# Causal attention by pairs of heads on row and column halves of TensorE, issued tile by tile

## What was changed

Two heads of one sequence are one step, eight steps in all. The numbers of the first head stand on partitions 0 to 63, those of the second on 64 to 127; for each product two matmuls of 64 rows are issued one behind the other, one on each row half, into two PSUM banks. The copies to the other half of the partitions go. The scores take four such pairs in place of two full matmuls a head: high keys by low queries, low by high, high by high, and ones by the row of maxima. In the value products the values are the weights (128 rows, 64 columns), the two heads on two column halves, and the probabilities move; the results come out transposed. The column of ones goes: GpSimd adds the probabilities of the tiles, TensorE adds them over partitions with a matrix of ones, VectorE takes reciprocals, which eight transfers a step spread over partitions, and GpSimd multiplies. The transposes at the end go. Work is issued in ten tiles a step (a tile fills up to 512 columns of each of two banks): maxima of the next step, scores of this, and the value products of two tiles earlier.

```diff
-            def score_rows(hd, b, m, first=False):
...
-                elif m >= 2 or not first:
-                    pe.wait_ge(rows_used, n * NM + m - 1)
-                to = sm[m % 2]
...
-                mm = pe.matmul(to[:, 0:cols], query_hh[b][:, P * j:P * (j + 1)], key_hl[b][:, HALF * c:HALF * c + cols], start=True, stop=not on_diag)
-                if on_diag:
-                    mm = pe.matmul(to[:, width - P:width], ident_b[:], mask_b[:], start=False, stop=True)
+            def score_rows(u, m):
+                if m:
+                    pe.wait_ge(rows_used, rows_until(u, m))
...
+                for j, c, width, at in m_tiles[m]:
+                    on_diag, cols = j // 4 == c, max(width, FAST)
+                    for x in range(2):
+                        mm = pe.matmul(sm[x][:, at:at + cols], q_hi[u % 2][heads[x], P * j:P * (j + 1)], k_hi[u % 2][heads[x], HALF * c:HALF * c + cols], start=True, stop=not on_diag)
+                    if on_diag:
+                        for r in range(2):
+                            first = at + width - P + DK * r
+                            for x in range(2):
+                                mm = pe.matmul(sm[x][:, first:first + DK], ahead[r][heads[x], :], ident_b[heads[x], :], start=False, stop=r == 1)
                 mm.then_inc(rows_done, 1)
...
-                pe.matmul(to, key_h1[b][:, keys], query_lm[b][:, queries], start=True, stop=False)
-                mm = pe.matmul(to, key_hl[b][:, keys], query_hh[b][:, queries], start=False, stop=not on_diag)
...
+                if tile >= 2:
+                    pe.wait_ge(probs_ready, probs_until(tile - 1))
...
+                    for x in range(2):
+                        pe.matmul(to[x][:, at - before:at + width], high_k[heads[x], keys], low_q[heads[x], queries], start=True, stop=False)
+                    for x in range(2):
+                        pe.matmul(to[x][:, at - before:at + width], low_k[heads[x], keys], high_q[heads[x], queries], start=False, stop=False)
+                    for x in range(2):
+                        pe.matmul(to[x][:, at - before:at + width], high_k[heads[x], keys], high_q[heads[x], queries], start=False, stop=False)
+                    for x in range(2):
+                        mm = pe.matmul(to[x][:, at - before:at + width], ones_r[heads[x], :], max_row[heads[x], queries], start=False, stop=not on_diag)
...
-                    mm = pe.matmul(pv[half][:, VW * (j % 4):VW * (j % 4 + 1)], p_t[:, at:at + P], v_head[b][:, i, :], start=(i == 0), stop=(i == j))
+                for half, i, width, at in s_tiles[t]:
+                    for x in range(2):
+                        mm = pe.matmul(pv[half][heads[x], HALF - width:HALF], v_all[u // 4][u % 4][:, i, heads[x]], probs[tile % P_RING][:, x, at:at + width], start=(i == 0), stop=(i == 4 * half + 3))
+                mm.then_inc(weighed, 1)
...
+            def sum_heads(u):
+                pe.wait_ge(summed, (u + 1) * SUMS)
...
+                for x in range(2):
+                    for half in range(2):
+                        first = 32 * (2 * x + half)
+                        mm = pe.matmul(pv[0][first:first + 32, :], ones_f[:], acc[:, x, half], start=True, stop=True)
...
+            def two_heads(u):
...
+                scores(u, 0)
+                rows(0)
+                scores(u, 1)
+                rows(1)
+                if u:
+                    weigh(u - 1, ST - 1)
+                    sum_heads(u - 1)
+                for t in range(2, ST):
+                    rows(t)
+                    scores(u, t)
+                    weigh(u, t - 2)
+                if u + 1 < UNITS:
+                    turn_maxima(u + 1)
+                if u + 2 < UNITS:
+                    project(u + 2, 0)
+                    project(u + 2, 1)
+                weigh(u, ST - 2)
...
+            def add_sum(u, t):
+                pool.wait_ge(probs_ready, probs_until(u * ST + t + 1))
+                for n, (half, i, width, at) in enumerate(s_tiles[t]):
+                    pool.wait_ge(summed, u * SUMS + sums_until[t] - len(s_tiles[t]) + n)
+                    pool.tensor_tensor(acc[:, :, half, HALF - width:], acc[:, :, half, HALF - width:], probs[(u * ST + t) % P_RING][:, :, at:at + width], ALU.add).then_inc(summed, 1)
...
+            def maxima(u, m):
+                dve.wait_ge(rows_done, u * MT + m + 1)
+                for x in range(2):
+                    for j, c, width, at in m_tiles[m]:
...
+                        dve.tensor_reduce(to, sm[x][:, at:at + width], AX.X, ALU.max, negate=True).then_inc(rows_used, 1)
...
+            def exponentials(u, t):
+                tile = u * ST + t
+                if tile >= P_RING:
+                    act.wait_ge(weighed, tile - P_RING + 1)
+                    act.wait_ge(summed, summed_until(tile - P_RING))
...
+                for x in range(2):
+                    for half, i, width, at in s_tiles[t]:
+                        act.activation(probs[tile % P_RING][:, x, at:at + width], st[2 * (t % 2) + x][:, at:at + width], ACT.Exp, scale=DK ** -0.5).then_inc(probs_ready, 1)
```

More of the change, by code:

```diff
@@ L79, with max_tiles, score_tiles, rows_until @@
 AX = mybir.AxisListType
[L82 to L88, removed]
+def max_tiles():
+    return [[(0, 0, P, 0), (1, 0, 2 * P, 2 * P)], [(2, 0, 3 * P, 0)], [(3, 0, HALF, 0)], [(4, 0, HALF, 0)],
+            [(4, 1, P, 0), (5, 1, 2 * P, 2 * P)], [(5, 0, HALF, 0)], [(6, 0, HALF, 0)], [(6, 1, 3 * P, 0)],
+            [(7, 0, HALF, 0)], [(7, 1, HALF, 0)]]
+def score_tiles():
     out = []
     for half in range(2):
[L92 to L95, removed]
+        out += [[(half, i, min(HALF, HALF * (half + 1) - P * i), 0)] for i in range(4 * half + 2)]
+        out += [[(half, 4 * half + 2, 2 * P, 0), (half, 4 * half + 3, P, 3 * P)]]
     return out
 def tower(nc, a, out):
[L100 to L104, removed]
+    m_tiles, s_tiles = max_tiles(), score_tiles()
+    MT, ST = len(m_tiles), len(s_tiles)
+    m_until = [2 * sum(len(tile) for tile in m_tiles[:n]) for n in range(MT + 1)]
+    s_until = [2 * sum(len(tile) for tile in s_tiles[:n]) for n in range(ST + 1)]
+    sums_until = (2, 2, 4, 5, 5, 6, 7, 8, 9, 11)
+    halves = (2, ST - 1)
+    def rows_until(u, m):
+        return u * m_until[MT] + m_until[m]
+    def probs_until(tile):
+        return tile // ST * s_until[ST] + s_until[tile % ST]
+    def summed_until(tile):
+        return tile // ST * SUMS + sums_until[tile % ST]
     with ExitStack() as ctx:
@@ L472, in _, with load_heads, spread_reciprocals @@
             sp.dma_start(pout_w[:], a["pout_w"].rearrange("p (c d) -> p c d", d=D)).then_inc(fourier_loaded, 16)
[L474 to L481, removed]
+            def load_heads(u):
+                sp.wait_ge(w_head_split, 2 * u)
+                sp.dma_start(w_head, a["w_qk"][u % 4]).then_inc(w_head_loaded, 16)
+            def spread_reciprocals(u):
+                sp.wait_ge(rec_ready, 2 * u + 2)
+                if u:
+                    sp.wait_ge(normalised, u)
+                else:
+                    sp.wait_ge(base_ready, 1)
+                for x in range(2):
+                    for half in range(2):
+                        for k in range(2):
+                            rows, first = slice(DK * x + 32 * k, DK * x + 32 * (k + 1)), 32 * (2 * x + half)
+                            sp.dma_start(rec_rows[rows, HALF * half:HALF * (half + 1)], rec[first:first + 32, :]).then_inc(rec_spread, 16)
+            load_heads(1)
+            load_heads(2)
+            for u in range(UNITS):
+                if u + 3 < UNITS:
+                    load_heads(u + 3)
+                if u:
+                    spread_reciprocals(u - 1)
             def load_w1(layer, e, i):
@@ L569, in _ @@
             pool.memset(max_cols[:], 0.0).then_inc(pool_const, 1)
[L570 to L582, removed]
+            pool.wait_ge(pool_const, 2)
+            pool.memset(ones_f[:], 1.0).then_inc(pool_const, 1)
+            pool.wait_ge(pool_const, 3)
+            fill(ones_r, slice(0, P), one, P).then_inc(pool_const, 1)
             def inverse_roots(n, b):
@@ L637, in _, with start_sum @@
[L637 to L645, removed]
+            pool.tensor_tensor(h[:], h[:], b_out[:].unsqueeze(1).broadcast_to([P, NT, D]), ALU.add).then_inc(base_ready, 1)
+            def start_sum(u, t, half, width):
+                pool.wait_ge(probs_ready, probs_until(u * ST + t + 1))
+                if half == 0 and u:
+                    pool.wait_ge(den_done, u)
+                two = [probs[(u * ST + t - 1 + k) % P_RING] for k in range(2)]
+                if width < HALF:
+                    pool.tensor_copy(acc[:, :, half, 0:HALF - width], two[0][:, :, 0:HALF - width]).then_inc(summed, 1)
+                pool.tensor_tensor(acc[:, :, half, HALF - width:], two[0][:, :, HALF - width:], two[1][:, :, 0:width], ALU.add).then_inc(summed, 1)
@@ L647, in split_w1 @@
+            for u in range(UNITS):
+                if u + 2 < UNITS:
```

(135 more changed lines are left out.)

440 lines of the change are left out of this document (159 added, 281 removed).

## The program it belongs to

```python
def _L0_attn_ref(x, W_in, b_in, W_out, b_out):
    N_HEADS = 8
    D_K = 64
    NEG = 1000000000.0
    B, L, C = x.shape            # 2, 1024, 128
    H, Dk = (N_HEADS, D_K)
    scale = Dk ** (-0.5)
    qkv = x @ W_in + b_in
    qkv = qkv.reshape(B, L, H, 3 * Dk)
    q, k, v = jnp.split(qkv, 3, axis=-1)
    attn = jnp.einsum('bihd,bjhd->bijh', q, k) * scale
    mask = jnp.tril(jnp.ones((L, L), dtype=x.dtype))[None, :, :, None]
    attn = attn * mask - NEG * (1.0 - mask)
    attn = jax.nn.softmax(attn, axis=2)
    res = jnp.einsum('bijh,bjhd->bihd', attn, v)
    res = res.reshape(B, L, H * Dk)
    res = res @ W_out + b_out
    return res + x
```

## Baseline

| what | before |
|---|---|
| median of three runs | 667.64 us (665.6 to 668.53) |
| the profiled execution, its time / its span | 665.64 us / 663.2 us |
| busy share of the span: TensorE, VectorE, ScalarE, GpSimd | 91%, 49%, 42%, 28% |
| 120 to 300 us (180.0 us, steps of the attention): TensorE busy / weight loads / VectorE / ScalarE / GpSimd | 180.0 / 154.9 / 118.5 / 91.6 / 29.2 us |
| 340 to 360 us (end of the attention): TensorE / VectorE / ScalarE | 19.34 / 1.91 / 7.51 us |
| granted TensorE clock, 80 to 380 us | 1.00 of full speed |

### Its profile

The page is one execution under the profiler, slowest core; times in us unless marked ns, Lnnn a source line. Parts: engine busy times, 40 slices in busy tenths (PEclk is TensorE's granted clock), DMA queues, the critical chain, the costliest instruction groups (busy, mean ns, idle before and its releaser), DMA issues.

```text
span 663.2 us, 12363 instructions
## 1 busy us (share of the span) xinstructions
PE 602.8 (91%) x4298; PEld 524.5 (79%) x4298; DVE 328.2 (49%) x884; ACT 275.9 (42%) x491; POOL 183.5 (28%) x235
## 2 busy tenths in 40 slices
PE   3686999999999999999999889999999849998992
PEld 2564887888888888888889768888887747897992
DVE  3645665666666666666611756222222588341112
ACT  2273454454545454554433325444442115442330
POOL 9526110121212111111400202111277022027772
PEclk9887999999999999999999998999999978999997
DMA  5221211222222221132201000111112120055984
GB/s 182 64 58 40 43 29 34 47 51 47 51 47 51 47 47 36 29 98 47 48 1 32 1 1 2 33 51 44 32 17 36 33 65 0 1 166 148 233 284 115
DMA packets 43121, 39.70 MB, mean 60 GB/s; under 512 B 10505, under 2 KB 34705, under 8 KB 43042
## 3 DMA queue, kind: packets, MB, share of 16 engines
q1 hardware_dynamic: 36212, 23.15, 12.1%
q0 software_dynamic: 5824, 15.64, 11.2%
q10 hardware_dynamic: 1056, 0.52, 0.3%
HBM read 23.60 MB, written 3.16 MB: 40 GB/s over the span
## 4 chain that ended last, share of the span: by engine, by line
PE 82%; DVE 8%; POOL 2%; ACT 2%; DMA 2%; issue 2%; SPq 0%; POOLq 0%; DVEq 0%; ACTq 0%
PE bank L1326 20%; PE bank L1462 10%; PE bank L1286 7%; PE bank L1307 6%; PE bank L1229 6%; PE bank L1308 5%; PE bank L1231 5%; PE bank L1230 5%; PE bank L1633 3%; PE bank L1604 3%; PE bank L1625 3%; POOL arena L705 2%; PE bank L1288 1%; PE bank L1310 1%; DVE ln L895 1%
## 5 line engine op out<-in xcount | busy, mean ns | idle before, releaser
L756 ACT ACTIVATE arena<-bank 128x512 f32<-128x512 f32 x192 | 92.4, 491 | 128.6 <-PE bank L1310 88.3
L1326 PE MATMUL bank<-arena 128*128 128x96 f32 x1152 | 144.9, 276 | 0.4 <-ACT arena L756 0.4
L1326 PEld LDWEIGHTS bank<-arena 128*128 128x128 f32 x1152 | 140.6, 193 | 4.2 <-issue 0.5
L934 DVE TENSOR_REDUCE max_part<-bank 128x1 f32<-128x512 f32 (+3 forms) x128 | 73.6, 589 | 33.8 <-PE bank L1286 18.6
L1286 PE MATMUL bank<-arena_r 128*128 128x512 f32 (+1 forms) x192 | 77.0, 412 | 3.7 <-DVE max_part L934 3.0
L1307 PE MATMUL bank<-arena_r 128*128 128x512 f32 x192 | 78.6, 409 | 1.8 <-DVE arena_r L946 1.4
L805 ACT ACTIVATE arena<-bank,b 128x512 f32<-128x512 f32 (+2 forms) x96 | 51.6, 546 | 65.2 <-PE bank L1231 65.1
L1462 PE MATMUL bank<-w,arena 128*128 128x128 f32 (+1 forms) x576 | 76.3, 276 | 0.6 <-ACT arena L805 0.6
L1462 PEld LDWEIGHTS bank<-w,arena 128*128 128x128 f32 (+1 forms) x576 | 68.6, 179 | 7.3 <-issue 2.2
L1109 DVE SCALAR_TENSOR_TENSOR arena<-bank,wsel_f,arena 128x128 f32<-128x128 f32 (+1 forms) x72 | 25.1, 350 | 88.0 <-PE bank L1462 87.6
L1308 PE MATMUL bank<-arena_r 128*128 128x512 f32 x192 | 67.3, 350 | 0.0
(11 more groups left out here) (227 smaller groups left out, 1085.7 us busy)
## 6 DMA issues: line engine op xcount, KB each, us to landing
arena<-in_w_g SPq DMA_DIRECT2D x34, 256.0 KB, 4.4
arena_r<-k_high_up POOLq DMA_DIRECT2D x32, 256.0 KB, 4.0
arena_r<-arena_r POOLq DMA_DIRECT2D x16, 256.0 KB, 2.9
w<-in_w_f SPq DMA_DIRECT2D x16, 256.0 KB, 2.8
w<-in_w_g SPq DMA_DIRECT2D x12, 256.0 KB, 3.2
inverse<-in_inverse SPq DMA_DIRECT2D x1, 896.0 KB
fwd_pair<-in_fwd_pair SPq DMA_DIRECT2D x1, 768.0 KB
w_head<-in_w_qk SPq DMA_DIRECT2D x8, 64.0 KB, 1.7
```

What stands on the lines that cost most here:

```text
L756: act.activation(p_t[:, s_first[c]:s_first[c] + width], st[c % 2][:, before:before + width], ACT.Exp, scale=DK ** -0.5).then_inc(probs_rea ...
L934: dve.tensor_reduce(to, sm[m % 2][:, 0:width], AX.X, ALU.max, negate=True).then_inc(rows_used, 1)
L1326: mm = pe.matmul(pv[half][:, VW * (j % 4):VW * (j % 4 + 1)], p_t[:, at:at + P], v_head[b][:, i, :], start=(i == 0), stop=(i == j))
```

## Forecast, written ahead of the run

TensorE was taken to bound the attention: two heads go from 36.0 to 27.6 us, 67 us saved over eight pairs. 667.6 - 67 - 10 (end) + 5 (start) = 595 us, 8 times in 10 between 566 and 630.

## Timing with the edit

Change in run time: -4.5%.

| what | before | after |
|---|---|---|
| median | 667.3 us (665.6 to 668.5) | 636.7 us (634.3 to 642.1) |
| the profiled execution, its time / its span | 665.6 / 663.2 us | 634.3 / 632.2 us |
| 120 to 240 us: busy share of TensorE, VectorE, ScalarE, GpSimd | 100%, 65%, 51%, 15% | 95%, 67%, 48%, 71% |

The ratio is 0.9554, 95% interval 0.9489 to 0.9619: faster by 30.6 us, where 72 us were forecast.

The account below looks back on a forecast made before the run.

Parts of the forecast that it names:

- The main cause: Attention's value products: values become weights, up to 512 probabilities move, two heads on column halves; 10.1 us saved per two heads.
- Row halves side by side: Attention scores: four half-height passes for two heads cost the same as two full ones for each, if halves overlap.
- The strongest way to the other side: Row halves run one after the other; scores and maxima cost 11 us more per two heads, kernel near 683 us; no own chance.
- The maxima's scores: Maxima of two heads on row halves need 4,864 columns instead of 9,728; 2.2 us saved.
- The products: Value products of two heads: from 144 records at 0.125 us, 18.0 us, to 7.9 us on column halves.
- the 3 us put down for short matmuls and changes: Per two heads, about 3 us added, an estimate, for twice as many short matmuls and changes between row and column halves.
- no other engine passes that: Against TensorE's 27.6 us for two heads: VectorE needs some 19 us, GpSimd some 20 us for its sums.
- The end: End of the attention: 64 transposes go, less an exposed chain, 10 us saved, besides the last pair's share of the pairs' saving.
- the 16 us: End of the attention: the 64 transposes that go were said to save about 16 us.
- The second term, the chain: End of the attention: an exposed chain of reciprocal, transfer and product takes 6 us of the transposes' saving.
- The start: Ahead of the first scores, two heads' maxima are now waited for: 5 us more.

## Review

### Why the prediction was right in direction and wrong in size

The kernel became faster, 667.3 to 636.7 us, ratio 0.9554 (0.9489 to 0.9619). 595 us was forecast, with 566 to 630 as the range. Put in the same places as the profiled execution, the forecast missed 41 us: 6.1 us ahead of the first transposition of the maxima, 10.5 us in the seven pairs of heads from there to the last transposition, 22.5 us from there to the Fourier stage (the end of the attention), and 2.0 us in the rest of the kernel.

**The main cause was named rightly.** The gain is that of the value products with the values as weights and up to 512 probabilities moving, two heads on two column halves: 15.5 us of TensorE for two heads before, 9.4 us after. Two heads went from 36.6 to 29.8 us, and seven such pairs gave 48.3 us. With the probabilities as weights again, and all else of the change in place, two heads took 37.1 us and the kernel 695.7 us in one run (some 683 us, an estimate, without a stretch at a granted clock of 0.58): slower than before the change. There a record moved 64 columns and took 0.121 us, before the change 96 columns and 0.108 us: the columns moved did not set the pace, which the prediction had put down to the weights.

**Row halves side by side: right.** The strongest way to the other side, two heads' scores one after the other and 683 us, did not come about: a pass of 512 columns for two heads takes 0.23 us, as one full-height pass did. The maxima's scores saved 2.6 us for two heads, where 2.2 were forecast; the scores stayed at about 10 us, as forecast.

**The products: mechanism right, size off.** 18.0 us for two heads before was 144 records at 0.125 us, the busy time by count. But the busy time of a group of records reaches beyond the start of the next line's matmul. Ten records of the kernel before and the line behind them:

```profile
204.02 1.25 PE L1326 MATMUL bank<-arena 128*128 128x96 f32 x10
205.11 0.27 PE L1293 MATMUL bank<-ident,max_cols 128*72 128x128 f32 x1
```

They are busy 1.25 us, and the next matmul starts 1.09 us behind the first of them. From start to start it is 0.108 us a record, so 15.5 us. After, 9.4 us in place of 7.9: TensorE goes to the column halves and back ten times a pair, and such a visit costs about 0.18 us (four fewer of them saved 0.7 us a pair). The products thus saved 6.1 us for two heads, not 10.1, and the 3 us put down for short matmuls and changes did not come on top. With 1.0 us for the column sums and 1.1 us more of waits, two heads took 29.8 us where 27.6 were forecast.

**The step that failed most: "no other engine passes that".** The prediction compared each engine's work with TensorE's. GpSimd's was sized about rightly: some 20 us a pair forecast for its sums, 17.2 us measured for them and 20.7 us for all that it does. But the question was where in its order it waits. The trace shows its instructions one behind another, and the multiplication of the pair before stood among the adds of this one, ahead of the last four of ten tiles, and waited 4.5 us a pair for the transfers of the reciprocals. The adds behind it ended late, and TensorE waited: 0.7 us in a steady pair, 4.4 us in the seventh, 4.6 us in the last. Behind the wait in the seventh, from 286 to 292 us, the granted clock was 0.54 besides. Putting the multiplications behind the adds, with the same work, brought the kernel from 636.7 to 623.8 us, and the stretch from the last transposition to the Fourier stage from 64.3 to 54.1 us.

**The end: -18 us forecast, +4 measured.** The forecast took off 8.4 us for the last pair and 10 us for the transposes that go: 64 of them, about 16 us, less an exposed chain of reciprocal, transfer and product of 6 us. The first term that failed is the 16 us. In the kernel before, four transposes and eight records of the projection took turns:

```profile
353.87 0.60 PE L1401 MATMUL bank<-ident,arena 128*128 128x128 f32 x4
354.30 1.06 PE L1411 MATMUL bank<-w_out,arena 128*128 128x128 f32 x8
```

Four take 0.43 us to the next matmul's start, and all 64 take 7.1 us. So 9 us of the saving were never there. The prediction does not say what its 16 us were taken from; 64 times the 0.27 us that one record lasts would be 17 us, which counts overlapping records more than once. The second term, the chain, takes 16.4 us from the column sums to the second sequence's projection, of which 3.4 us are the reciprocals and about 8 us the eight transfers, but the first sequence's projection fills much of it, and TensorE stood idle 4.3 us for it, where 6 us had been put down. What the prediction had not counted is GpSimd's order again: the inverse roots of the next normalisation stood 4.6 us behind weight splits in its queue. With these splits ahead of the last multiplication, on top of the late multiplications, the kernel took 619.7 us, and the stretch behind the last transposition 51.2 us; the forecast for that stretch, 41.8 us, is 50.7 us with the transposes sized right. In the kernel with the change alone the projections also ran partly at the lower clock (0.50 from 312 to 318 us): 18.5 us in place of 14.6.

**The start: +5 us forecast, +11 measured.** Two heads' maxima must be taken before the first scores, and they have one pair of banks, so TensorE and VectorE take turns, 2.3 us a tile. The granted clock was 0.60 of full speed from 59.4 to 76.4 us in the execution with the change, where TensorE was busy 12.4 of 17.0 us. With the first pair's maxima shortened alone, the kernel took 628.1 us. How much of this is the turns and how much the lower clock is open, and so is what the order of the projections there costs.

**What is left.** With late multiplications, short first maxima and no division in the last pair the kernel took 605.7 us (ratio 0.9075, 0.9046 to 0.9104). That does not close the sum, since it leaves out work that the forecast had counted: the 6 us chain and part of the first maxima. It shows that the losses at the two ends come off together, and that what they leave lies in the pairs, which take 29.1 us each where 27.6 were forecast (8.4 us in seven), and behind the last transposition.

### What to carry to other kernels

When a product is paced by its weights, turn it round so that the small side is loaded and the wide side moves, and put two heads on halves of the array; price it from start to start, not from busy time or the mean of one record by count: 64 transposes put at 16 us were 7.1 us. When a reduction moves to an engine that was idle, follow that engine's queue in order: its total was 71% of the time here and it still held up TensorE, since one wait for a transfer stood ahead of work that was due sooner. Count the first and the last round of a pipeline separately: against the kernel before, the two ends took back 15 of the 48 us.

### What the runs showed of the hardware that was not expected

- A small VectorE instruction can take the length of a GpSimd one: 128x8 elements took 2.00 us (at 326.9 us) while GpSimd multiplied 1,024 columns from 326.5 to 328.9 us, and the same instruction took 0.17 us before the change. With the last multiplication left out it takes this:

```profile
306.94 0.17 DVE L921 TENSOR_SCALAR var_eps<-mv 128x8 f32<-128x8 f32 x1
307.19 1.65 POOL L607 TENSOR_TENSOR rstd<-var_eps,minus_half 128x8 f32<-128x8 f32 x1 [6.31 <-DVE var_eps L921]
```

  In the steady pairs the 128x8 minimum took 965 ns on average where the 128x4 one took 162 ns before; the first 128x8 one, at 70.3 us, when GpSimd stood idle, took 0.17 us. Maxima, read from PSUM, were not slowed (690 and 679 ns). The Trainium skill, "SBUF — State Buffer", section "SBUF: two separate sides", says that GpSimd and some VectorE instructions (those in a two-port mode or with two inputs in SBUF) share a pair of ports as an exclusive lock, which the one that starts first holds for its whole instruction. The trace agrees: the short instruction ended at 328.89 us, with GpSimd's at 328.86.
- Going from row halves to column halves and back cost 0.18 us a time, from four fewer in a pair and 0.7 us less in the products (0.4 us less with the passes beside them). The Trainium skill, "TensorEngine Tiling (Array Packing)", section "Tiling Modes", says that changing the tiling mode drains TensorE, and gives no time; the trace agrees with the direction.
- A reciprocal of 256 columns took 1.74 us, 6.8 ns a column, where a maximum over 512 took 0.68 us.
- At the start TensorE's granted clock stayed at the lower level, 1.2 GHz, for 27 us with GpSimd's multiplications put behind its adds (0.50 from 61 to 88 us), and was 0.60 on average over 17 us in the kernel after. In both, TensorE had waited for VectorE again and again just before and meanwhile.
